# The feed-forward stages: a block end without the GpSimd drain, and the shared expert's early down products taken as fp32r parts whose low half GpSimd makes

**Trace summary.** How to read it: one execution, slowest core, us unless ns; L and a number is a source line. 1 busy time by engine, 2 the same in 40 slices (tenths; PEclk the granted TensorE clock), 3 DMA queues, 4 the chain that set the end, 5 groups by cost and what they waited for, 6 DMA issues and landing times. The chain is left out here.

```text
span 1071.9 us, 16173 instructions
## 1 busy us (share of the span) xinstructions
PE 973.5 (91%) x4707; PEld 685.5 (64%) x4707; DVE 741.6 (69%) x1197; ACT 601.2 (56%) x1129; POOL 594.4 (55%) x465
## 2 busy tenths in 40 slices
PE   5899989888899899999997869887899899999997
PEld 2323333233466799999995436645567699999996
DVE  3899999999488466666665687645478566666665
ACT  5576566765643455555553876576742455555553
POOL 1389797999510888538612737530110788635732
PEclk8999989999999999999999889988999999999999
DMA  4222223343411134211103000000421233212104
GB/s 145 50 71 73 82 67 91 79 107 89 157 53 56 36 93 122 71 57 34 49 13 97 27 0 2 1 1 0 149 62 33 51 91 88 60 57 72 53 26 123
DMA packets 60399, 69.40 MB, mean 65 GB/s; under 512 B 6232, under 2 KB 42848, under 8 KB 60320
## 3 DMA queue, kind: packets, MB, share of 16 engines
q1 hardware_dynamic: 55328, 58.15, 18.7%
q0 software_dynamic: 4992, 10.23, 3.9%
HBM read 57.74 MB, written 10.62 MB: 64 GB/s over the span
## 5 line engine op out<-in xcount | busy, mean ns | idle before, releaser
L764 POOL TENSOR_TENSOR a_hc<-a_h,a_c_sb 128x512 f32<-128x512 f32 x128 | 159.5, 1268 | 40.3 <-DVE a_h L672 40.3
L449 PE MATMUL ps<-a_hc,eye 128*128 128x512 f32 x256 | 134.1, 640 | 8.6 <-POOL a_hc L764 7.6
L589 ACT ACTIVATE ps<-a_delta,a_neg_a 128x512 f32<-128x512 f32 x128 | 87.3, 687 | 64.8 <-DVE a_h L672 64.3
L449 PEld LDWEIGHTS ps<-a_hc,eye 128*128 128x128 f32 x256 | 45.7, 196 | 76.2 <-issue 40.0
L672 DVE TENSOR_TENSOR_SCAN a_h<-ps,a_state,a_b_u 128x512 f32<-128x512 f32 x64 | 78.6, 1263 | 3.1 <-ACT ps L589 2.1
L672 DVE TENSOR_TENSOR_SCAN a_h<-ps,a_b_u 128x512 f32<-128x512 f32 x64 | 75.2, 1206 | 4.2 <-ACT ps L589 4.0
L1126 PE MATMUL ps<-g_ring_rounded,g_q_hi_rounded 128*128 x312 | 77.0, 337 | 0.0
L1126 PE MATMUL ps<-f_ring_rounded,f_q_hi_rounded 128*128 x312 | 77.0, 337 | 0.0
L995 POOL DMA_INDIRECT g_rows<-xn_rows,g_source x39 | 37.0, 949 | 62.5 <-DVE g_source L1520 51.4
L995 POOL DMA_INDIRECT f_rows<-xn_rows,f_source x39 | 37.4, 960 | 58.0 <-DVE f_source L1520 46.9
L652 DVE TENSOR_TENSOR a_b_u<-a_du,ps 128x1024 f32<-128x1024 f32 x57 | 68.0, 1192 | 0.1
(11 more groups left out here) (483 smaller groups left out, 2810.0 us busy)
## 6 DMA issues: line engine op xcount, KB each, us to landing
a_c_sb<-c_rows SPq DMA_DIRECT2D x64, 256.0 KB, 3.3
f_ring<-in_gu SPq DMA_DIRECT2D x16, 469.0 KB, 4.6
g_ring<-in_gu SPq DMA_DIRECT2D x16, 469.0 KB, 4.3
f_ring<-in_dn SPq DMA_DIRECT2D x8, 512.0 KB, 5.9
g_ring<-in_dn SPq DMA_DIRECT2D x8, 512.0 KB, 5.8
xn_rows<-f_work SPq DMA_DIRECT2D x8, 256.0 KB, 3.6
f_rows<-token_rows SPq DMA_DIRECT2D x8, 256.0 KB, 5.1
xn_rows<-g_work SPq DMA_DIRECT2D x8, 256.0 KB, 2.8
```

The lines of the kernel that those rows point to most:

```text
L449: nc.tensor.matmul(ps[:, Y + f, :], k.eye[:, :], hc[:, s % WAITING, :], start=False, stop=(n == NST - 1)).then_inc(y_added, 1)
L589: nc.scalar.activation(ps[:, A + m % NA, :], delta[:, f, cols(g)], ACT.Exp, scale=neg_a[:, f, n:n + 1])\
L764: nc.gpsimd.tensor_tensor(hc[:, m % WAITING, :], h[:, s % DEPTH, :], c_sb[:, i % RING, :], ALU.mult)\
```

**Old kernel.**

| | before |
|---|---|
| median of 3 runs | 1072.92 us (1072.66 to 1074.78) |
| the profiled execution | 1073.7 us, span 1071.9 us |
| mean granted TensorE clock | 0.963 of full speed |
| TensorE busy | 973.5 us (91% of the span) |
| VectorE busy | 741.6 us (69%) |
| ScalarE busy | 601.2 us (56%) |
| GpSimd busy | 594.4 us (55%) |

**Task.**

```python
def _L0_ffn_ref(hidden_states, gate_weight, shared_gate_up, shared_down, experts_gate_up, experts_down):
    E, TOPK, I = 8, 2, 938
    def _swiglu(x, gate_up, down):
        h = jnp.einsum('bsd,fd->bsf', x, gate_up)
        g, u = jnp.split(h, 2, axis=-1)
        return jnp.einsum('bsi,di->bsd', jax.nn.silu(g) * u, down)
    x = hidden_states
    out = _swiglu(x, shared_gate_up, shared_down)
    logits = jnp.einsum('bsd,ed->bse', x, gate_weight)
    probs = jax.nn.softmax(logits.astype(jnp.float32), axis=-1)
    top_p, sel = jax.lax.top_k(probs, TOPK)
    top_p = top_p / (jnp.sum(top_p, axis=-1, keepdims=True) + 1e-08)
    cw = jnp.sum(top_p[..., None] * jax.nn.one_hot(sel, E, dtype=top_p.dtype), axis=2)
    for e in range(E):
        y = _swiglu(x, experts_gate_up[e], experts_down[e])
        out = out + cw[..., e:e + 1] * y
    return out

x = x + mixer_a(layernorm(x))
x = x + _L0_ffn_ref(layernorm(x), ...)      # stage f
x = x + mixer_b(layernorm(x))
x = x + _L0_ffn_ref(layernorm(x), ...)      # stage g
```

**Patch.** The FFN's block no longer ends with the drain of GpSimd's queue. For the tiles q < 21 the product goes to SBUF (a buffer free after the norm), ScalarE copies its high part from there, GpSimd subtracts to make the low part, and the down product is the three-product form; the second load of the shared expert's down weights is gone. GpSimd splits the first routed expert's weights in five pieces, one after every third low part.

```diff
@@ -849,13 +849,13 @@
...
-    plain_loaded, centred, squared, var_ready, log_done, rstd_ready, normed, x_high, x_low, logits_ready, tokens_turned, \
+    low_by_pool, centred, squared, var_ready, log_done, rstd_ready, normed, x_high, x_low, logits_ready, tokens_turned, \
...
@@ -870,16 +870,14 @@
     LAST = (5, 6, 5, 6)
     XB, TR, Y2 = 4, 5, 7
     NQ = NCH * TILES
-    PLAIN, COUNT, FIND, SOURCES = 19, 7, 20, 22
+    EARLY, COUNT, FIND, SOURCES = 21, 7, 20, 22
     done = 0 if logs is not None else ready
 
     def pace(q):
-        return 0 if q <= 3 else 5 if q < 9 else 1 if q < PLAIN else 3
-
-    plain_dn = prods[:, 1, :].rearrange("p (i m) -> p i m", i=TILES)
+        return 0 if q <= 3 else 5 if q < 9 else 1 if q < 19 else 3
 
     def split(n):
-        return max(0, n - PLAIN)
+        return max(0, n - EARLY)
 
     L = EXPERTS
     N = TT * EXPERTS
@@ -919,7 +917,7 @@
     def down_of(ring, place):
         return ring[:, place, 2 * GW:EW].rearrange("p (i h m) -> p i h m", i=TILES, h=2)
 
-    with stage, nc.Block() as block:
+    with stage, nc.Block(no_gpsimd_drain=True) as block:
 
         @block.sync
         def _(sp):
@@ -930,7 +928,6 @@
                 sp.dma_start(low[:, INTER:GW], d["gu"][n - 1, :, INTER:GW]).then_inc(done, 16)
                 sp.dma_start(dn[:, :, 1, :], d["dn"][n, :, :].rearrange("(i p) m -> p i m", p=P)).then_inc(done, 16)
 
-            sp.dma_start(plain_dn[:, :, :], d["dn"][0, :, :].rearrange("(i p) m -> p i m", p=P)).then_inc(plain_loaded, 16)
             load_expert(1)
             load_expert(2)
             for used in cleared:
@@ -966,20 +963,39 @@
 
         @block.gpsimd
         def _(pool):
-            def split_expert(n):
+            def split_parts(n):
                 place = (n - 1) % RING
                 high, low, dn = ring[:, place, 0:GW], ring[:, place, GW:2 * GW], down_of(ring, place)
                 raw, raw_dn = raw_ring[:, place, GW:2 * GW], down_of(raw_ring, place)
                 pool.wait_ge(w_loaded[place], 48 * ((n - 1) // RING + 1))
                 nc.gpsimd.tensor_copy(high, raw).then_inc(w_high, 1)
+                yield
                 nc.gpsimd.tensor_copy(dn[:, :, 0, :], raw_dn[:, :, 1, :]).then_inc(w_high, 1)
+                yield
                 pool.wait_ge(w_high, 2 * n - 1)
-                nc.gpsimd.tensor_tensor(low, raw, high.bitcast(F32), ALU.subtract)
+                for part in (slice(0, INTER), slice(INTER, GW)):
+                    nc.gpsimd.tensor_tensor(low[:, part], raw[:, part], high[:, part].bitcast(F32), ALU.subtract)
+                    yield
                 pool.wait_ge(w_high, 2 * n)
                 nc.gpsimd.tensor_tensor(dn[:, :, 1, :], raw_dn[:, :, 1, :], dn[:, :, 0, :].bitcast(F32),
                                         ALU.subtract).then_inc(w_ready, 1)
-
-            split_expert(1)
+                yield
+
+            def split_expert(n):
+                for _ in split_parts(n):
+                    pass
+
+            def low_part(q):
+                m = k_of(q % TILES)
+                pool.wait_ge(high_ready, q + 1)
+                nc.gpsimd.tensor_tensor(p_at(q_lo, q, m), p_at(norm_rs, q, m), p_at(q_hi, q, m).bitcast(F32),
+                                        ALU.subtract).then_inc(low_by_pool, 1)
+
+            first = split_parts(1)
+            for q in range(EARLY):
+                low_part(q)
+                if q % 3 == 2:
+                    next(first, None)
             pool.wait_ge(k.first_row, 16)
             pool.wait_ge(rows_stored, 16 * TOP * NCH)
             pool.wait_ge(source_ready, 1)
@@ -1076,12 +1092,10 @@
                     pe.wait_ge(tokens_copied, NCH)
                 if q == 2 * TILES:
                     pe.wait_ge(x_added, 1)
-                if q < PLAIN:
-                    pe.wait_ge(prod_done, q + 1)
-                    nc.tensor.matmul(ps[:, SUMS[c], :], plain_dn[:, i, :], p_at(norm_sq, q, P),
-                                     start=(i == 0), stop=(i == TILES - 1)).then_inc(summed, 1)
-                    return
-                pe.wait_ge(low_ready, split(q + 1))
+                if q < EARLY:
+                    pe.wait_ge(low_by_pool, q + 1)
+                else:
+                    pe.wait_ge(low_ready, split(q + 1))
                 product(ps[:, SUMS[c], :], k.sh_dn[:, i, 0, :], k.sh_dn[:, i, 1, :],
                         p_at(q_hi, q, P), p_at(q_lo, q, P), i == 0, i == TILES - 1).then_inc(summed, 1)
 
@@ -1166,7 +1180,6 @@
                 logits_of(0)
             turn_tokens(0)
             pe.wait_ge(k.shared_ready, 6)
-            pe.wait_ge(plain_loaded, 16)
             for q in range(NPRE):
                 gate_up(q)
                 if q < 3:
@@ -1250,7 +1263,8 @@
                     act.wait_ge(summed, q - 3)
                 if q >= NPRE:
                     act.wait_ge(summed, SLOT_TILES + max(NPRE, q - 3))
-                nc.scalar.activation(p_at(q_hi, q, m), up_at(q, m), ACT.Copy).then_inc(high_ready, 1)
+                nc.scalar.activation(p_at(q_hi, q, m), p_at(norm_rs, q, m) if q < EARLY else up_at(q, m), ACT.Copy)\
+                    .then_inc(high_ready, 1)
 
             def evac(j):
                 for half in range(2):
@@ -1303,7 +1317,7 @@
                 silu(q)
                 if q == 3:
                     exponentials()
-                if q > PLAIN:
+                if q:
                     high(q - 1)
                 if 0 < q < NCH:
                     copy_tokens(q)
@@ -1537,14 +1551,14 @@
                     up = ps[UT:UT + TAIL, G + q % 2, :]
                 if split(q - 2):
                     dve.wait_ge(low_ready, split(q - 2))
-                if 4 <= q < PLAIN:
+                if 4 <= q < EARLY:
                     dve.wait_ge(summed, q - 3)
-                to = p_at(norm_sq, q, m) if q < PLAIN else up_at(q, m)
+                to = p_at(norm_rs, q, m) if q < EARLY else up_at(q, m)
                 nc.vector.tensor_tensor(to, gate_at(q, m), up, ALU.mult).then_inc(prod_done, 1)
 
             def low(q):
                 m = k_of(q % TILES)
-                dve.wait_ge(high_ready, split(q + 1))
+                dve.wait_ge(high_ready, q + 1)
                 nc.vector.tensor_tensor(p_at(q_lo, q, m), up_at(q, m), p_at(q_hi, q, m).bitcast(F32), ALU.subtract)\
                     .then_inc(low_ready, 1)
 
@@ -1600,7 +1614,7 @@
             routing = itertools.chain(route(), locate(), fill_table())
             for q in range(NPRE):
                 product(q)
-                if q > PLAIN:
+                if q > EARLY:
                     low(q - 1)
                 if q == 3:
                     softmax()
@@ -1614,7 +1628,6 @@
                     add(q // 8 - 1)
             low(NPRE - 1)
             dve.wait_ge(prod_done, NPRE)
-            dve.wait_ge(summed, PLAIN)
             nc.vector.memset(prods[:, :, INTER:], 0.0).then_inc(rest_zero, 1)
             add(2)
             for j in range(SLOT_TILES):
```

More of the change, by code:

```diff
@@ L857, in ffn_stage @@
         stored = sems(
-            "plain_loaded centred squared var_ready log_done rstd_ready normed x_high x_low logits_ready tokens_turned "
+            "low_by_pool centred squared var_ready log_done rstd_ready normed x_high x_low logits_ready tokens_turned "
             "tokens_copied rows_stored router_step exp_ready chosen_ready counts_ready spots_ready found_ready "
```

**Estimate beforehand.** The prediction took VectorE, as busy as TensorE while routing runs, to absorb nearly all of TensorE's saving. Drain gains of 3.7 and 0.3 us less 0.3 us lost per FFN gave -3.4 us: 1069.5 us, range 1065.5 to 1074.

**Outcome.** New time over old: 1.0225, so slower.

The changed kernel takes 1098.1 us (1091.8 to 1101.3) against 1072.8 before: the ratio is 1.0225, 95% interval 1.0197 to 1.0253, so it is about 25 us slower (21 to 27 by the interval). In the profiled executions (spans of 1096.9 and 1071.9 us) all of it lies in the two stretches in which the shared expert's tiles run beside the routing. From each FFN's first matmul to its first routed tile, FFN f takes 84.9 us after and 69.2 before, FFN g 90.6 and 73.5: +15.7 and +17.1. (Before the change the 24 shared tiles of FFN f run until 349.3 us, not until about 337.) The stretch from FFN f's first routed tile to mixer B gets 5.4 us shorter; the rest of the kernel takes 2.4 us less in all.

What follows compares the result with a forecast made beforehand.

Steps and rivals of the forecast that it cites:

- The drain costs 3.7 us at the end of FFN f: End of FFN f, before mixer B: GpSimd's drain holds the boundary about 3.7 us, all on the path; the change removes it.
- the guess: End of FFN g: output stores run beside the drain, so only 0.3 us of gain was counted there.
- Three fp32r products are cheaper than a plain one by 3.2 us per FFN: Shared tiles: 0.69 us against 0.86 saves TensorE 3.2 us per FFN over 19 tiles; nearly all becomes waiting for VectorE.
- The new work goes to engines with room: Shared tiles: ScalarE and GpSimd take the added work; 0.3 us of loss per FFN, mostly at the start.
- The strongest way to be slower: Shared tiles: GpSimd's chain paces; TensorE waits 1.2 us behind each split piece, about 1078 us; chance of slower 0.12.
- the sum: Whole kernel: -3.7 - 0.3 + 2 x 0.3 = -3.4 us, giving 1069.5 us.

**Why the prediction was wrong.**

The prediction was 1069.5 us, 3.4 us faster; the kernel became 25 us slower. The main cause is that GpSimd's subtractions and VectorE's routing operations take turns: an operation of VectorE with both inputs in SBUF does not run while a GpSimd instruction that reads SBUF is under way, nor the other way round. Over the shared tiles of the two FFNs VectorE's busy time rose from 51.9 and 51.0 us to 67.8 and 70.2, though it has two operations fewer in each, and those stretches, which VectorE paces while the routing runs, grew by 15.7 and 17.1 us. When GpSimd kept every hop and wait of the change but wrote constants in place of its subtractions there, the kernel took 1064.6 us, 0.76% less than before.

The page "SBUF — State Buffer" of the Trainium skill, section "Who interferes with whom", has this rule: a DVE instruction with two SBUF inputs contends with a GpSimd instruction that reads SBUF, not with one that only writes it. The trace agrees: 1.14 and 1.43 us for operations that took 0.29, 0.68 us unchanged for a product with one input in PSUM beside a subtraction, and 1.52 us unchanged for a comparison under a memset.

Step by step:

- *The drain costs 3.7 us at the end of FFN f and 0.3, a guess, at the end of the kernel.* Right in kind, and for the boundary in size: 4.04 us from VectorE's last operation to mixer B became 0.35; the guess was half of the 0.6 found. Without the drain as the only change the kernel took 1067.3 us, 0.6% less than before, 6.7 us with an interval of 4.2 to 9.1; 4.3 us of it are seen at the two block ends.
- *Three fp32r products are cheaper than a plain one by 3.2 us per FFN, but VectorE turns nearly all of it into a wait.* Right in FFN g, in part in FFN f, and the saving that was forecast was too large. With constants written in place of GpSimd's subtractions, TensorE's busy time in the two stretches fell by 1.7 and 1.8 us, and the stretches shrank by 1.9 and 0.2; VectorE had two operations fewer in each.
- *The new work goes to engines with room, at 0.3 us per FFN.* This is the step that failed: the stretches lost 15.7 and 17.1 us, not 0.3. It took idle time on GpSimd as free time. GpSimd had room, but while a subtraction of 1.28 us ran, VectorE's operations with two SBUF inputs waited, and VectorE had no time to spare. The kernel before with 19 such subtractions per FFN added, for which no matmul waits, took 1104.8 us against 1074.1.
- *The strongest way to be slower: GpSimd's chain paces the tiles, 1078 us.* The side was right, but not the mechanism, and the size was too small. The sum does not come out either: 12 us of waits less 4 for the drain is 8 us above the 1072.9 before, 1081 us. TensorE did wait for GpSimd's low parts, 6.9 and 8.1 us in the two stretches, but with every hop kept and the subtractions gone these waits fell to 1.8 each and the stretches are as short as before.

The trace before the change held the evidence, where the split's GpSimd subtractions met such an operation of VectorE. Its timeline in FFN f:

```profile
292.64 4.19 POOL L977 TENSOR_TENSOR f_ring_rounded<-f_ring,f_ring_rounded 128x1876 fp32r<-128x1876 f32 x1
292.65 0.69 DVE L1543 TENSOR_TENSOR f_q_hi<-f_prods,ps 128x512 f32<-128x512 f32 x1 [1.84 <-PE ps L1045]
293.25 4.12 DVE L1343 TENSOR_TENSOR f_x_lo<-xn,f_x_hi 128x512 fp32r<-128x512 f32 x1
```

A subtraction of VectorE that takes 0.69 us elsewhere took 4.12 and ended 0.54 us after GpSimd's; the product with an input in PSUM, which ran beside the same GpSimd operation, took its usual 0.69. (In FFN g the same operation took 1.24 us once.) GpSimd's split ended at 299.6 us, and then GpSimd was idle until the gathers at 346.5, beside the whole routing. The change put 21 low parts and the five split pieces into just that stretch.

Per FFN the change sets 24 GpSimd subtractions that read two tensors (21 low parts, three split pieces) beside that routing, and VectorE's busy time rose by 15.9 and 19.2 us: 0.7 to 0.8 us for each. That is the term that the sum lacked.

**What to carry to other kernels.**

Before work is moved to GpSimd, look at what VectorE does in the same stretch: if it runs operations with both inputs in SBUF and sets the pace, a GpSimd instruction that reads SBUF can cost a large part of its own duration there, however idle GpSimd is; here it was 0.7 to 0.8 us for each, at 1.28 us for a subtraction that meets nothing. Ask the trace before for one operation of VectorE that is far longer than its equals, and for what GpSimd did at that moment. A part of a change that wins (here the drain) can be taken alone: 1067.3 us.

**What the runs showed of the hardware beyond what was expected.**

- The waiting appears as busy time of the operation that waits, not as idle time in front of it: 0.29 us became 1.43, and the list of VectorE's waits in FFN g after the change names TensorE and ScalarE, not GpSimd.
- The waiting is not only of two-input operations. A VectorE cast of 1x39 with one SBUF input took 1.15 us beside a GpSimd subtraction and 0.16 before; where GpSimd wrote constants instead of subtracting, a cast of 128x32 took 0.46 us beside a memset and 0.18 before.
- A GpSimd copy, which reads one tensor, holds VectorE as a subtraction does: 0.91 us instead of 0.19 for a multiplication of 128x32 with two SBUF inputs.
- It goes both ways: GpSimd's subtraction of 128x512 took 1.29 us in the median and up to 2.6 us.
- VectorE's waiting seems to have come back on TensorE's clock. With 19 subtractions per FFN added to the kernel before, TensorE was busy for 7.47 of 11 us in one stretch and then ran at 0.73 of full speed; over the shared tiles its unchanged matmuls took 7.5 and 8.5 us more, at 0.90 and 0.88. That the one caused the other was not tested.
